# New instruction orders, PSUM banks and weighting places in a Mamba and ternary-FFN block on eight cores

**Trace summary.** How to read it: one execution, slowest core, us unless ns; L and a number is a source line. 1 busy time by engine, 2 the same in 40 slices (tenths; PEclk the granted TensorE clock), 3 DMA queues, 4 the chain that set the end, 5 groups by cost and what they waited for, 6 DMA issues and landing times.

```text
span 103.0 us, 1934 instructions; the slowest of 8 cores (101.2 to 103.0 us)
## 1 busy us (share of the span) xinstructions
PE 93.8 (91%) x605; PEld 78.8 (77%) x605; DVE 67.1 (65%) x162; ACT 65.3 (63%) x171; POOL 58.0 (56%) x77
## 2 busy tenths in 40 slices
PE   5988798999799999999969999999999997788974
PEld 5976687999799999999744667776765696567773
DVE  1020331000178999999899969999989998893970
ACT  4001133316799999999899999979319821656540
POOL 6304620000000499998939999979999993226600
PEclk9999999999999999999999999999999999999999
DMA  1989999999702500000893000000000000000011
GB/s 20 266 211 273 300 347 319 340 311 311 248 31 75 211 3 0 0 0 4 169 317 115 0 0 0 0 0 6 0 0 0 0 3 0 0 0 10 0 30 51
DMA packets 3276, 10.23 MB, mean 99 GB/s; under 512 B 417, under 2 KB 1233, under 8 KB 3138
## 3 DMA queue, kind: packets, MB, share of 16 engines
q1 hardware_dynamic: 3248, 10.07, 32.6%
q10 hardware_dynamic: 18, 0.03, 0.1%
HBM read 9.68 MB, written 0.44 MB: 98 GB/s over the span
## 4 chain that ended last, share of the span: by engine, by line
PE 69%; DVE 11%; DMA 9%; ACT 4%; issue 2%; SPq 1%; POOL 1%; DVEq 0%; ACTq 0%
PE ps L1088 16%; PE ps L1166 15%; PE ps L1198 13%; DMA xp<-x 9%; PE ps L1063 6%; PE ps L1100 5%; PE ps L1021 2%; PE ps L1038 2%; PE ps L1212 2%; DVE sm L988 2%; DVE rings L866 2%; PE ps L1111 1%; PE ps L1229 1%; PE ps L1145 1%; PE ps L1132 1%
## 5 line engine op out<-in xcount | busy, mean ns | idle before, releaser
L535 POOL TENSOR_TENSOR rings<-rings,Cs 128x408 f32<-128x408 f32 (+2 forms) x30 | 32.0, 1077 | 22.1 <-DVE rings L866 21.9
L866 DVE TENSOR_TENSOR_SCAN rings<-dec,ps 128x408 f32<-128x408 f32 (+2 forms) x30 | 30.7, 1051 | 1.2 <-PE ps L1166 0.4
L660 ACT ACTIVATE dec<-dlt,A 128x96 f32<-128x96 f32 (+1 forms) x96 | 28.9, 394 | 0.2 <-ACT cw L639 0.2
L1166 PE MATMUL ps<-rings,ident 128*128 128x255 f32 (+3 forms) x88 | 19.3, 369 | 0.2 <-ACT ps L671 0.2
L1166 PEld LDWEIGHTS ps<-rings,ident 128*128 128x128 f32 x88 | 15.4, 189 | 4.7 <-issue 1.3
L1088 PE MATMUL ps<-xinT,cw 128*128 128x128 f32 (+2 forms) x144 | 16.9, 277 | 0.4 <-ACT xinT L608 0.4
L1088 PEld LDWEIGHTS ps<-xinT,cw 128*128 128x128 f32 x144 | 16.5, 191 | 0.7 <-ACT xinT L608 0.7
L1198 PE MATMUL ps<-cw 85*128 85x425 f32 (+1 forms) x36 | 15.6, 547 | 1.0 <-DVE rings L866 1.0
L1021 PE MATMUL ps<-ones 128*128 128x128 f32 x90 | 13.5, 313 | 1.1 <-DVE ones L747 1.1
L1021 PEld LDWEIGHTS ps<-ones 128*128 128x128 f32 x90 | 13.1, 228 | 1.3 <-DVE ones L747 1.1
L1198 PEld LDWEIGHTS ps<-cw 85*128 85x128 f32 x36 | 6.4, 190 | 4.9 <-issue 4.5
(11 more groups left out here) (126 smaller groups left out, 118.3 us busy)
## 6 DMA issues: line engine op xcount, KB each, us to landing
cw<-conv_w SPq DMA_DIRECT2D x4, 576.0 KB, 13.9
Cs<-c_rows SPq DMA_DIRECT2D x2, 680.0 KB, 6.6
raw<-f_in SPq DMA_DIRECT2D x1, 1024.0 KB, 17.4
wdx<-w_dtx SPq DMA_DIRECT2D x1, 720.0 KB, 19.5
Cs<-c_rows SPq DMA_DIRECT2D x1, 612.0 KB, 4.9
wi<-w_in SPq DMA_DIRECT2D x1, 576.0 KB, 11.2
row<-rows SPq DMA_DIRECT2D x1, 544.0 KB, 20.5
head<-first SPq DMA_DIRECT2D x1, 525.5 KB, 7.6
```

What stands on the lines that cost most here:

```text
L535: product = pool.tensor_tensor(h, h, flat(Cs[t][:, s0:s0 + ns, :]), ALU.mult)
L660: last = act.activation(to, src, ACT.Exp, scale=A[:, c, s:s + 1])
L866: dve.tensor_tensor_scan(ring[k % RING][:, 0:n], flat(dec[g][:, c, TILES_OF[g].index(t), s0:s0 + ns, :]), w, 0.0, ALU.mult, ALU.add).then_ ...
L1166: last = pe.matmul(bank(b, nc_ * M[t], P, cs[0] * M[t]), ident[:], h[:, :, r * M[t]:(r + 1) * M[t]], start=False, stop=(end and r == left ...
```

**Old kernel.**

| | before |
|---|---|
| median of 3 runs | 104.74 us (104.55 to 106.54) |
| profiled execution, its own time | 104.7 us |
| span of its slowest core (core 5) | 103.0 us |
| spans of the 8 cores | 101.2 to 103.0 us |
| granted TensorE clock | 1.00 of full on all cores |
| busy: TensorE | 93.8 us (91%) |
| busy: VectorE | 67.1 us (65%) |
| busy: ScalarE | 65.3 us (63%) |
| busy: GpSimd | 58.0 us (56%) |

**Task.**

```python
h = patch_embedding(x)                  # 16 patches an image, HIDDEN = 192
h = concat([cls_tok, h], axis=1)        # (128, 17, 192)
h = h + mamba(layernorm(h))
h = h + ffn(layernorm(h))

def mamba(x):                           # INNER = 384, STATE = 16
    x_inner, z = split(x @ W_in)
    x_conv = silu(conv1d(x_inner, 4 taps, full 384 x 384) + conv_b)
    Bm, Cm = split(x_conv @ W_x)
    delta = softplus(x_conv @ W_dt + b_dt)
    for t in range(17):
        h = exp(delta[t] * A) * h + (delta[t] * x_conv[t]) * Bm[t]
        y[t] = sum_over_states(h * Cm[t])
    y = (y + D * x_conv) * silu(z)
    return layernorm(y @ W_out) * gamma + beta

def ffn(x):                             # FFN = 512, weights rounded to -1, 0, 1
    up, gate = split(bitlinear(x, w_in, g_in))
    return bitlinear(silu(gate) * up, w_out, g_out)
# bitlinear: rmsnorm, 8-bit rounding of each row by its largest value,
# weight scale = 1 / mean(abs(w)), then the product
```

**Modification.** Only tables change; the operations and their sizes stay, but for these points. `PAIRED` names five groups where it named four. `DVE_WEIGHED` gives the multiplication by C of units 13, 25 and 29 to VectorE. The copy of C of the first group of states (`keep_c`) goes from ScalarE to VectorE, and the weighting of the first tile's feed-forward row (`weigh`, 0) from VectorE to GpSimd. The rest is order: all three weight sums stand in ScalarE's table ahead of the first softplus, the total of the weight sums behind the sums of the first tile, the rounding of the weights behind unit 21, where no decays are left. The first tile's sums 0, 1 and 2 stand together before inflow 11, and the second tile's normalisation (`out_normal`, 1) behind the last scan.

```diff
--- before.py
+++ after.py
@@ -94,7 +94,7 @@
 
 
 SPLIT_SUMS = {(2, 2): ((0, 1), (2,))}
-PAIRED = {(0, 1), (0, 3), (2, 0), (0, 0)}
+PAIRED = {(0, 0), (0, 3), (1, 1), (2, 0), (2, 2)}
 PE_MADE = {(1, 2), (2, 1), (2, 2), (1, 0), (1, 1), (2, 0)}
 TURNED = sorted({t for t, _ in PE_MADE})
 C_SELECTED = {(0, 0)}
@@ -103,7 +103,7 @@
 HALVED = {NT - 1}
 D_BY_PE = {0, 1}
 ZEROED = [t for t in range(NT) if t not in D_BY_PE]
-DVE_WEIGHED = set()
+DVE_WEIGHED = {13, 25, 29}
 
 
 def sum_parts(t, i):
@@ -129,98 +129,101 @@
 
 SP_ORDER = ['in0', 'in1', 'x1', 'wi', 'tap2', 'tap1', 'tap0', 'tap3', 'raw1', 'dtx', 'raw2', 'wo', 'rows']
 PE_BEFORE = {
-    0: [("warm", 12, 0, 7), ("emb", 0, 0, 0), ("warm", 2, 0, 7), ("emb", 0, 1, 0), ("emb", 1, 0, 5),
-        ("turnx", 0, 0, 4), ("turnx", 1, 0, 0), ("warm", 3, 0, 7), ("xin", 0, 0, 3), ("turnx", 2, 0, 6), ("conv", 0, 0, 3),
-        ("conv", 0, 1, 3), ("warm", 0, 0, 7), ("conv", 0, 2, 3), ("conv", 0, 3, 0), ("conv", 0, 4, 0),
-        ("conv", 0, 5, 0), ("conv", 0, 6, 3), ("w", 0, 0, 2)],
-    1: [("conv", 0, 7, 0), ("conv", 0, 8, 5), ("conv", 0, 9, 5), ("conv", 0, 10, 5), ("conv", 0, 11, 5),
-        ("warm", 0, 0, 1), ("dt", 0, 0, 3), ("bc", 0, 0, 1), ("xin", 1, 0, 5), ("dt", 0, 1, 3), ("warm", 0, 0, 7),
-        ("dt", 0, 2, 6), ("w", 1, 0, 2)],
-    2: [("dterm", 0, 0, 7), ("selB", 0, 0, 4), ("selC", 0, 0, 0), ("conv", 1, 0, 1), ("zero", 0, 0, 7),
-        ("zero", 0, 0, 7), ("conv", 1, 1, 1), ("conv", 1, 2, 1), ("conv", 1, 3, 1), ("w", 2, 0, 6)],
-    3: [("conv", 1, 4, 1), ("conv", 1, 5, 1), ("w", 3, 0, 5)],
-    4: [("zero", 0, 0, 7), ("conv", 1, 6, 1), ("w", 4, 0, 5)],
-    5: [("selB", 0, 1, 2), ("zero", 0, 0, 7), ("conv", 1, 7, 1), ("conv", 1, 8, 1), ("conv", 1, 9, 1),
-        ("conv", 1, 10, 1), ("conv", 1, 11, 1), ("w", 5, 0, 6)],
-    6: [("selB", 0, 2, 3), ("z", 0, 0, 4), ("z", 1, 0, 2), ("w", 6, 0, 5)],
-    7: [("wsum", 0, 0, 6), ("bc", 1, 0, 1), ("dt", 1, 0, 5), ("w", 7, 0, 4)],
-    8: [("selB", 0, 3, 3), ("w", 8, 0, 0)],
-    9: [("bT", 1, 0, 1), ("bT", 2, 0, 4), ("sum", 0, 0, 7), ("w", 9, 0, 0)],
-    10: [("sum", 1, 0, 7), ("sum", 2, 0, 7), ("turnu", 1, 0, 0), ("w", 10, 0, 1)],
-    11: [("turnu", 2, 0, 4), ("w", 11, 0, 1)],
...
+    0: [("warm", 12, 0, 7), ("emb", 0, 0, 4), ("warm", 2, 0, 7), ("emb", 0, 1, 4), ("turnx", 0, 0, 1),
+        ("emb", 1, 0, 2), ("turnx", 1, 0, 6), ("warm", 3, 0, 7), ("xin", 0, 0, 3), ("turnx", 2, 0, 0),
+        ("xin", 1, 0, 4), ("conv", 0, 0, 3), ("conv", 0, 1, 3), ("conv", 0, 2, 3), ("conv", 0, 3, 0),
+        ("conv", 0, 4, 0), ("conv", 0, 5, 0), ("conv", 0, 6, 3), ("conv", 0, 7, 0), ("conv", 0, 8, 2),
+        ("conv", 0, 9, 2), ("conv", 0, 10, 2), ("conv", 0, 11, 2), ("conv", 1, 0, 5), ("bc", 0, 0, 0),
+        ("dt", 0, 0, 3), ("dt", 0, 1, 7), ("w", 0, 0, 4)],
+    1: [("dt", 0, 2, 6), ("conv", 1, 1, 5), ("selB", 0, 0, 2), ("w", 1, 0, 0)],
+    2: [("selC", 0, 0, 3), ("z", 0, 0, 1), ("conv", 1, 2, 5), ("conv", 1, 3, 5), ("w", 2, 0, 7)],
+    3: [("conv", 1, 4, 5), ("conv", 1, 5, 5), ("selB", 0, 1, 4), ("conv", 1, 6, 5), ("conv", 1, 7, 5),
+        ("conv", 1, 8, 5), ("selB", 0, 2, 3), ("conv", 1, 9, 5), ("conv", 1, 10, 5), ("conv", 1, 11, 5),
+        ("dterm", 0, 0, 7), ("w", 3, 0, 0)],
...
+    6: [("z", 1, 0, 6), ("selB", 0, 3, 2), ("w", 6, 0, 4)],
...
+    8: [("bc", 1, 0, 0), ("bT", 1, 0, 5), ("w", 8, 0, 0)],
...
+    10: [("dt", 1, 0, 6), ("w", 10, 0, 5)],
+    11: [("bT", 2, 0, 4), ("sum", 0, 0, 7), ("sum", 1, 0, 7), ("sum", 2, 0, 7), ("turnu", 1, 0, 6),
+        ("turnu", 2, 0, 1), ("wsum", 0, 0, 4), ("w", 11, 0, 3)],
...
     13: [("w", 13, 0, 2)],
...
-    17: [("sum", 3, 0, 7), ("w", 17, 0, 4)],
...
-    19: [("out", 0, 0, 2), ("w", 19, 0, 0)],
-    20: [("dterm", 1, 0, 7), ("w", 20, 0, 6)],
-    21: [("sum", 4, 0, 7), ("w", 21, 0, 3)],
...
-    23: [("sum", 5, 0, 7), ("w", 23, 0, 2)],
...
-    25: [("sum", 6, 0, 7), ("w", 25, 0, 1)],
-    26: [("turn1", 0, 0, 2), ("w", 26, 0, 4)],
-    27: [("zero", 1, 0, 7), ("out", 1, 0, 2), ("w", 27, 0, 6)],
-    28: [("dterm", 2, 0, 7), ("w", 28, 0, 5)],
-    29: [("sum", 7, 0, 7), ("w", 29, 0, 6)],
-    len(UNITS): [("gate", 0, 0, 4), ("up", 0, 0, 3), ("sum", 8, 0, 7), ("sum", 9, 0, 7), ("sum", 10, 0, 7),
-        ("out", 2, 0, 4), ("turn1", 1, 0, 3), ("turn2", 0, 0, 5), ("gate", 1, 0, 0), ("up", 1, 0, 6),
-        ("warm", 8, 0, 7), ("turn1", 2, 0, 2), ("gate", 2, 0, 3), ("up", 2, 0, 2), ("warm", 12, 0, 7),
-        ("ffn2", 0, 0, 5), ("turn2", 1, 0, 4), ("turn2", 2, 0, 2), ("turn2", 2, 1, 3), ("ffn2", 1, 0, 4),
-        ("ffn2", 2, 0, 0), ("warm", 8, 0, 7)],
...
+    16: [("sum", 3, 0, 7), ("w", 16, 0, 5)],
...
+    18: [("dterm", 1, 0, 7), ("out", 0, 0, 4), ("sum", 4, 0, 7), ("w", 18, 0, 1)],
...
+    25: [("sum", 5, 0, 7), ("w", 25, 0, 6)],
...
+    27: [("sum", 6, 0, 7), ("w", 27, 0, 3)],
...
+    29: [("out", 1, 0, 0), ("dterm", 2, 0, 7), ("w", 29, 0, 5)],
+    len(UNITS): [("sum", 7, 0, 7), ("sum", 8, 0, 7), ("turn1", 0, 0, 6), ("sum", 9, 0, 7), ("sum", 10, 0, 7),
+        ("gate", 0, 0, 1), ("up", 0, 0, 4), ("out", 2, 0, 2), ("turn1", 1, 0, 4), ("gate", 1, 0, 6),
+        ("warm", 8, 0, 7), ("up", 1, 0, 5), ("turn1", 2, 0, 4), ("gate", 2, 0, 1), ("up", 2, 0, 3),
+        ("warm", 12, 0, 7), ("turn2", 0, 0, 0), ("turn2", 1, 0, 4), ("ffn2", 0, 0, 6), ("turn2", 2, 0, 0),
+        ("turn2", 2, 1, 3), ("ffn2", 1, 0, 1), ("ffn2", 2, 0, 5), ("warm", 8, 0, 7)],
 }
 DVE_BEFORE = {
     0: [("first_moments", 0), ("normalise", 0), ("first_moments", 1), ("normalise", 1), ("first_moments", 2),
-        ("normalise", 2), ("clamp_delta", 0, 0), ("make_delta", 0, 0), ("make_eye", 0), ("split_bc", 0),
-        ("clamp_delta", 0, 1), ("clamp_delta", 0, 2), ("make_delta", 0, 1), ("make_delta", 0, 2)],
-    8: [("split_bc", 1)],
+        ("make_eye", 0), ("normalise", 2), ("split_bc", 0), ("clamp_delta", 0, 0), ("clamp_delta", 0, 1),
+        ("clamp_delta", 0, 2), ("make_delta", 0, 0), ("make_delta", 0, 1), ("make_delta", 0, 2), ("keep_c", 0, 0)],
+    7: [("split_bc", 1)],
     9: [("clamp_delta", 1, 0)],
-    10: [("make_delta", 1, 0), ("weight_scales", 0)],
-    15: [("scan_out", 0)],
-    16: [("out_moments", 0)],
+    10: [("make_delta", 1, 0)],
+    14: [("weight_scales", 0)],
+    15: [("scan_out", 0), ("weigh_state", 13)],
+    17: [("out_moments", 0)],
     18: [("out_normal", 0)],
-    21: [("first_scales", 0)],
-    24: [("scan_out", 1)],
-    26: [("out_moments", 1)],
-    29: [("out_normal", 1)],
-    len(UNITS): [("ffn_gate", 0), ("first_scales", 1), ("weigh", 0), ("scan_out", 2), ("ffn_amax", 0),
-        ("second_scales", 0), ("out_moments", 2), ("out_normal", 2), ("first_scales", 2), ("ffn_gate", 1),
-        ("ffn_gate", 2), ("ffn_amax", 1), ("second_scales", 1), ("ffn_amax", 2), ("second_scales", 2),
-        ("quantise_second", 2, 1), ("final", 0), ("keep_second", 2, 1), ("final", 1), ("final", 2)],
+    27: [("scan_out", 1), ("weigh_state", 25)],
+    29: [("out_moments", 1)],
+    len(UNITS): [("first_scales", 0), ("weigh_state", 29), ("out_normal", 1), ("scan_out", 2), ("first_scales", 1),
+        ("ffn_gate", 0), ("out_moments", 2), ("out_normal", 2), ("first_scales", 2), ("ffn_gate", 1),
+        ("ffn_amax", 0), ("second_scales", 0), ("ffn_gate", 2), ("ffn_amax", 1), ("second_scales", 1),
+        ("ffn_amax", 2), ("second_scales", 2), ("quantise_second", 2, 1), ("final", 0), ("keep_second", 2, 1),
+        ("final", 1), ("final", 2)],
 }
 ACT_BEFORE = {
-    0: [("keep_embedding", 0), ("normal_T", 0), ("keep_embedding", 1), ("normal_T", 1), ("x_inner", 0),
-        ("conv_silu", 0, 0), ("conv_silu", 0, 1), ("weight_sums", 0), ("normal_T", 2), ("conv_silu", 0, 2),
-        ("softplus", 0, 0), ("weight_sums", 1)],
-    1: [("x_inner", 1), ("softplus", 0, 1), ("softplus", 0, 2), ("keep_c", 0, 0)],
-    3: [("weight_sums", 2)],
+    0: [("keep_embedding", 0), ("normal_T", 0), ("normal_T", 1), ("keep_embedding", 1), ("normal_T", 2),
+        ("x_inner", 0), ("x_inner", 1), ("conv_silu", 0, 0), ("conv_silu", 0, 1), ("weight_sums", 0),
+        ("weight_sums", 1), ("conv_silu", 0, 2), ("weight_sums", 2), ("softplus", 0, 0), ("softplus", 0, 1),
+        ("softplus", 0, 2)],
     8: [("conv_silu", 1, 0), ("z_silu", 0), ("z_silu", 1)],
-    11: [("keep_b", 1), ("softplus", 1, 0)],
-    12: [("keep_b", 2)],
+    9: [("keep_b", 1)],
+    10: [("keep_b", 2)],
+    11: [("softplus", 1, 0)],
     13: [("keep_uT", 1)],
-    14: [("keep_uT", 2)],
-    len(UNITS): [("weight_round", 0), ("keep_residual", 0), ("quantise_first", 0), ("weight_level", 0),
-        ("weight_round", 1), ("weight_round", 2), ("keep_first", 0), ("d_term", 2), ("weight_level", 1),
-        ("weight_level", 2), ("gate_silu", 0), ("quantise_first", 1), ("sum_squares", 0), ("quantise_second", 0),
-        ("keep_residual", 1), ("keep_first", 1), ("gate_silu", 1), ("quantise_first", 2), ("keep_second", 0),
-        ("keep_residual", 2), ("keep_first", 2), ("sum_squares", 1), ("gate_silu", 2), ("sum_squares", 2),
```

(57 more changed lines are left out.)

**After the run.** Faster: a run takes 1.1% less time than it did.

The changed kernel takes 104.66 us (median of 12 runs, 103.13 to 107.89), the kernel before 105.54 us (12 runs, 104.19 to 106.54). The medians take in executions in which some cores had a lower clock; the ratio leaves these out, and is 0.9887 with a 95% interval of 0.9846 to 0.9927: 0.7 to 1.5% faster.

A forecast was written before the change was run, and what follows sets the result against it. The prediction took VectorE's nearly gapless scans, then TensorE's last sums, the gating product and the feed-forward tail, as the bound. Gating near 86.1 us as before, tail +0.3 us, waits -0.5 us: sum -0.2 us, giving 104.5 us, range 102.9 to 106.0.

The forecast's parts named there:

- Between first and last scan VectorE has hardly a gap: VectorE, 33.6 to 83.4 us: claimed almost no idle time across the 30 scans of 1.0 us each.
- the gaps at 1 us: Between the scans on VectorE: waits of about 1 us may partly close, credited as -0.5 us.
- The first scan later: Ahead of the scans: new TensorE order (0.4 us) and copy of C (0.6 us) delay the first scan about 1.0 us.
- The copy of C on VectorE: Ahead of the first scan: moving this copy to VectorE costs an estimated 0.6 us, judged by the 0.58 us product.
- The weighings on VectorE: VectorE takes three weightings: two before the last scan add 1.2 us, the last, after it, 0.9 us.
- The closing sums and the normalisation: End of scans: pairing saves about 1 us of 4.83; last scan 0.8 us sooner, but gating still near 86.1 us.
- The tail: Feed-forward work after the gating product, some 16 us: the first tile's now competes with the last tile's, +0.3 us.
- The ways to the slow side: First tile's sums in one block, or weight sums ahead of softplus, hold up the scans some 2 us, giving 106.5 us.

**Why the prediction was right, and which of its terms were wrong.**

**The main cause.** The gain is made while the first tile is scanned: from the first scan to the first gating (VectorE's product behind that tile's sums) it takes 24.38 us instead of 25.61 us, less 0.3 us for a later first scan and 0.15 us in the tail. The new tables up to unit 11 alone brought all of it (ratio 0.9887, as the whole change). Two measures are shown to carry it: inflow products that don't go to the PSUM bank which the scan before them reads, and a TensorE stream that has fewer waits ahead of the scans. With shared banks put back into the new kernel, the first tile took 25.19 instead of 24.38 us, of which the later stages gave back 0.3 us. With the second input product, its copy and the first piece of the second convolution put back to their old places, the way from the second group's embedding product to the first gating took 47.46 instead of 46.95 us. Each cost about half of the gain: some 0.5 us in the stages, ratios 0.9946 and 0.9943, whose intervals overlap that of the change. The banks alone, in the kernel before, brought nothing (0.9994). The weight sums, moved out of the first tile's way, are a third candidate. With them and the banks moved in the kernel before, the scan of unit 11 came 42.6 us behind the embedding product, against 43.3 us before and 42.2 us after; a stall behind that point hid their share of the whole, and it stays open. Nor was the copy of C tested alone, whose move frees ScalarE of 0.49 us ahead of its decays.

**Outcome and range.** The forecast was 104.5 us, from 102.9 to 106.0, most likely within 2%; it came to 104.66 us, 1.1% faster. That held. That the median fell within 0.2 us of the forecast is luck: the gain was forecast as 0.2 us from 104.74 us, and it was 0.8 us in the stages and 1.2 us (0.8 to 1.6) in the timed runs, in which the kernel before had a median of 105.54 us.

**"Between first and last scan VectorE has hardly a gap" was the step that failed.** On core 0 before, it stands idle for 2.7 us between the first and the last scan, in gaps of 0.07 to 0.9 us; after, for 0.25 us. The prediction put the gaps at 1 us and credited half. Those of the first tile, some 1.2 us, became the gain; those behind it, 1.4 us, were filled by the work that VectorE took over. Three of the gaps of 0.2 us were waits of VectorE for itself: the product waits for the end of the scan because the program gave both one bank.

**The first scan later.** Forecast 1.0 us, measured 0.33 us from the second group's embedding product (22.24 to 22.57 us) on core 5 and most others, and 1.04 us on core 0. The second input product and the piece of the second convolution went in part into waits that TensorE had anyway, 0.42 us for a copy and 0.56 us for an activation. The copy of C on VectorE took 0.58 us, where 0.6 us was forecast.

**The weighings on VectorE (three multiplications by C) were too cheap in the sum.** Forecast 1.2 us for two and 0.9 us for the last; they took 1.64, 0.79 and 1.53 + 0.56 us. They wait for GpSimd's product to end (see below). Still they pay beside the other new tables: with them back on GpSimd the stretch from first to last gating took 27.4 instead of 26.8 us, and the tail 14.75 instead of 14.38 us.

**The closing sums and the normalisation.** Right in kind: eight products fewer, the last scan sooner, and then the weighing, the scales and the normalisation in front of the last gating product. VectorE's normalisation now ends at 83.38 us and TensorE's sums at 83.04 us, ahead of the gating at 83.70 us; before, the sums ended at 86.04 us and the gating followed at 86.08 us. So VectorE and no longer TensorE is the last to be waited for. From first to last gating nothing is won, 26.85 to 26.79 us. On core 0, where the embedding product starts at the same time in both, the last scan ends at 79.3 instead of 82.0 us, 2.7 us sooner and not 0.8 us; most of that is given back to the work put behind it. Without the new pairing first to last gating takes 27.5 us.

**The tail.** Forecast 0.3 us longer, measured 0.15 us (14.23 to 14.38 us).

**The ways to the slow side came only in part.** They were put at 2 us. On core 5 the weight sums ahead of the first softplus found ScalarE idle. On core 0 the first of them waited 0.95 us for its weights to arrive, and the first scan came 0.7 us later than on core 5. The first tile's sums in one block didn't hold up the scans, as the first of them starts 1.05 us sooner (core 5), measured from the embedding product.

**What to carry to other kernels.**

Where one engine looks saturated, compare the spacing of equal instructions: three scans 0.2 us late were a bank shared with the product behind them. A wait removed alone can be worth nothing: the kernel before with its banks apart was not faster, because ScalarE's decays came just in time for the old gaps and VectorE waited 0.44 us for them instead; look at what the next wait would be, and move both. And give an engine something that is ready ahead of each wait on another engine, here an input product ahead of a convolution. But look at when its inputs arrive on every core: the same order that fills a wait on one core can wait for a transfer on another.

**What the runs showed of the hardware.**

GpSimd and VectorE held each other up in products of two tiles in SBUF. GpSimd's timeline of the kernel after, core 5:

```profile
56.53 0.60 POOL L560 TENSOR_TENSOR res<-res,row 85x192 f32<-85x192 f32 x1
57.08 1.28 POOL L538 TENSOR_TENSOR rings<-rings,Cs 128x510 f32<-128x510 f32 x1
58.31 1.05 POOL L560 TENSOR_TENSOR res<-res,row 85x192 f32<-85x192 f32 x1
...
73.00 1.26 POOL L538 TENSOR_TENSOR rings<-rings,Cs 128x510 f32<-128x510 f32 x1
...
79.24 1.09 POOL L538 TENSOR_TENSOR rings<-rings,Cs 128x425 f32<-128x425 f32 x1
```

VectorE's product of 128x510 starts at 57.28 us and takes 1.64 us, to 58.92 us; GpSimd's ends at 58.36 us, so that 0.56 us are VectorE's own. GpSimd's next addition takes 1.05 us where one of the same size took 0.60 us at 56.53 us. VectorE's two products of 128x425, at 73.94 us (0.79 us long) and at 79.27 us (1.53 us long), each end 0.47 us behind GpSimd's. The Trainium skill, page "SBUF — State Buffer", section "SBUF: two separate sides", says of the port pair that the two engines share that it "is an **exclusive lock**, not a bandwidth split"; the three weighings agree with it.

TensorE's clock fell after a wait. In the kernel before with the weight sums moved late, their total went to a bank that ScalarE frees late. TensorE was busy throughout up to some 52 us, then waited 3.29 us (core 0); the granted clock was 0.62 in the next 4 us and 0.50 in the 4 us behind them, the lower of its two levels (1.2 GHz) against 2.4 GHz. The first tile took 32 to 34 us instead of 25.6 us. The wait and the low clock behind it together cost 8 to 10 us of 105 (ratios 1.0771 and, with the banks apart too, 1.0931). The Trainium skill, page "TensorE: Matmul & The Clock Gate", section "HAM oscillation — how this bites in real kernels", tells of a matmul kernel whose waits send the clock down again and again; here it fell once, and from 72 us on it was full again on all eight cores.
